# VectorE adds the bias table and the mask to the attention scores; expert 0 of the gated layers is computed in split products like the others, with the first two experts' weights split by GpSimd

**Trace summary.** How to read it: one execution, slowest core, us unless ns; L and a number is a source line. 1 busy time by engine, 2 the same in 40 slices (tenths; PEclk the granted TensorE clock), 3 DMA queues, 4 the chain that set the end, 5 groups by cost and what they waited for, 6 DMA issues and landing times. The chain is left out here.

```text
span 594.2 us, 12003 instructions; the slowest of 8 cores (583.3 to 594.2 us)
## 1 busy us (share of the span) xinstructions
PE 564.6 (95%) x4564; PEld 463.2 (78%) x4564; DVE 383.4 (65%) x827; ACT 353.1 (59%) x760; POOL 66.7 (11%) x75
## 2 busy tenths in 40 slices
PE   6999899999999999798999999999998999999986
PEld 5777799986644444586789999997888999997764
DVE  4678646568899995106466688745455778745566
ACT  3455666742567768443556777643558788853460
POOL 0485454301000000000000000000000000000020
PEclk8999999999999999799999899999998999999997
DMA  8883100007820000019615865442006646100000
GB/s 217 266 247 102 43 1 2 2 21 249 260 86 1 2 2 2 0 48 318 180 40 161 269 214 208 143 145 88 2 0 202 225 152 226 50 2 1 2 0 18
DMA packets 44230, 62.31 MB, mean 105 GB/s; under 512 B 7727, under 2 KB 37260, under 8 KB 43982
## 3 DMA queue, kind: packets, MB, share of 16 engines
q1 hardware_dynamic: 44174, 61.56, 32.7%
HBM read 57.83 MB, written 5.03 MB: 106 GB/s over the span
## 5 line engine op out<-in xcount | busy, mean ns | idle before, releaser
L2169 DVE TENSOR_REDUCE self_mp<-ps 128x1 f32<-128x512 f32 x128 | 81.3, 685 | 5.6 <-PE ps L2036 2.9
L1640 DVE TENSOR_TENSOR f_hl<-ps,f_hh 128x256 fp32r<-128x256 f32 x112 | 47.5, 424 | 53.9 <-ACT ps L1592 47.6
L2141 ACT ACTIVATE self_pr<-ps 128x1024 f32<-128x1024 f32 x64 | 65.4, 1025 | 26.2 <-PE ps L2102 26.2
L1482 PE MATMUL ps<-f_xh,f_w1h 128*128 128x256 f32 x224 | 65.8, 294 | 0.0
L1482 PE MATMUL ps<-f_w2h,f_hh 128*128 128x256 f32 x224 | 64.8, 289 | 0.0
L1484 PE MATMUL ps<-f_xh,f_w1l 128*128 128x256 f32 x224 | 64.6, 288 | 0.0
L1483 PE MATMUL ps<-f_xl,f_w1h 128*128 128x256 f32 x224 | 64.6, 288 | 0.0
L1483 PE MATMUL ps<-f_w2l,f_hh 128*128 128x256 f32 x224 | 64.5, 288 | 0.0
L1484 PE MATMUL ps<-f_w2h,f_hl 128*128 128x256 f32 x224 | 64.4, 287 | 0.0
L1482 PEld LDWEIGHTS ps<-f_xh,f_w1h 128*128 128x128 f32 x224 | 44.2, 197 | 0.5 <-issue 0.3
L1483 PEld LDWEIGHTS ps<-f_xl,f_w1h 128*128 128x128 f32 x224 | 44.3, 198 | 0.2
(11 more groups left out here) (381 smaller groups left out, 1280.0 us busy)
## 6 DMA issues: line engine op xcount, KB each, us to landing
raw<-in_f_w SPq DMA_DIRECT2D x38, 1024.0 KB, 9.1
raw<-in_fa_w SPq DMA_DIRECT2D x2, 1024.0 KB, 12.8
self_kk<-self_keys SPq DMA_DIRECT2D x1, 2048.0 KB, 13.8
bias_table<-bias_by_offset SPq DMA_DIRECT2D x2, 616.0 KB, 8.4
x_tok<-in_x_rows SPq DMA_DIRECT2D x4, 256.0 KB, 6.3
square_a_sb<-in_square_a SPq DMA_DIRECT2D x1, 1024.0 KB, 8.6
rows_a<-in_rows_a SPq DMA_DIRECT2D x1, 1024.0 KB, 12.1
square_slots<-in_square_s SPq DMA_DIRECT2D x1, 1024.0 KB, 13.6
```

Of the source, the lines that this page charges most:

```text
L1482: pe.matmul(out, st_h, mv_h, start=first, stop=False, skip_group_check=True)
L1640: dve.tensor_tensor(hl[:, f % RING, :], full, hh[:, f % RING, :].bitcast(F32), ALU.subtract).then_inc(h_split, 1)
L2141: act.activation(pr[:, step // 2 % 2, :, heads[0]:heads[0] + 2, :].rearrange("p k h q -> p h k q"), m.ps[:, 2 * (step % 2):2 * (step % 2) ...
L2169: dve.tensor_reduce(mp[:, g % 2, i, j, half:half + 1], source, AX, ALU.max).then_inc(misc_free, 1)
```

**Timings so far.**

| | before |
|---|---|
| median time, 3 runs | 601.75 us |
| the profiled execution's own time | 596.35 us |
| its span (slowest core, core 4) | 594.2 us |
| spans of the 8 cores | 583.3 to 594.2 us |
| TensorE busy | 564.6 us, 95% |
| VectorE busy | 383.4 us, 65% |
| ScalarE busy | 353.1 us, 59% |
| GpSimd busy | 66.7 us, 11% |
| granted clock, span's mean on core 4 | 0.971 |

**Reference program.**

```python
# attention of layer 2 (letter c in the kernel), 16 heads of 16
scores = einsum('bhtd,bhsd->bhts', q, k) + bias          # bias from a table by relative position
weights = softmax(scores)
# attention of layer 3 (letter d)
att = einsum('bhtd,bhsd->bhts', q, k) * (1.0 / sqrt(D))
att = softmax(where(mask == 0, -inf, att))
# gated layer f1: all 8 experts for every row, top 4 weighted
h = gelu(einsum('bsd,edh->bseh', x, up_w))                # 256 -> 1024, 8 experts
out = sum over the top 4 of weight * einsum('bseh,ehd->bsed', h, down_w)
# gated layer f2: the same with silu, biases, a two-layer router and the top 2
h = silu(einsum('nd,edh->enh', xt, we1) + be1)
y = xt + einsum('ne,end->nd', w, einsum('enh,ehd->end', h, we2) + be2)
```

**Change tried.** In attentions c and d the product by the identity is dropped and VectorE adds the bias table or the mask row to the scores before the maximum; TensorE now waits for this addition, and not for the subtraction, before it overwrites a scores bank. In b, c and d ScalarE copies all 8 heads of a transposed unit, where in c and d VectorE had copied 4 of them. In both gated layers expert 0 is computed in three fp32r products too. GpSimd rounds and splits the weights of experts 0 and 1, beginning at the start of the region; ScalarE and VectorE do so from expert 2 on. VectorE splits the layer's input before the first expert, and the router's operations of f2 move from expert 1 to expert 0.

```diff
-    low_heads = 8 if adjust == "replace" else 4
+    low_heads = 4 if by_chunks else 8
...
             if n >= 2:
-                pe.wait_ge(s_sub, n - 1)
+                pe.wait_ge(adjusted if adjust else s_sub, n - 1)
...
-                if adjust == "keep":
-                    mm = pe.matmul(to, m.ident[:, :], low[:, :, :].rearrange("p h s -> p (h s)"), start=False, stop=True)
-                if adjust == "bias":
-                    head = hv * part + 4 * j
-                    mm = pe.matmul(to, m.ident[:, :], bias_t[:, i, head:head + 4, :].rearrange("p h s -> p (h s)"), start=False, stop=True)
...
+            if adjust == "keep":
+                dve.tensor_tensor(s4, source, low[:, :].unsqueeze(1).unsqueeze(1).broadcast_to([P, nj, 4, S2]), ALU.add).then_inc(adjusted, 1)
+            if adjust == "bias":
+                head = hv * (n % nr)
+                dve.tensor_tensor(s4, source, by_bank(bias_t[:, i, head:head + hv, :]), ALU.add).then_inc(adjusted, 1)
+            if adjust:
+                dve.wait_ge(adjusted, n + 1)
                 source = s4
...
             for k in range(KD):
-                if e == 0:
-                    mm = pe.matmul(m.ps[:, f % RING, 0:TB], raw1(0)[:, k, at_f], src[:, k, :], start=k == 0, stop=k == KD - 1)
-                else:
-                    s = nth(e) % slots
-                    mm = three(m.ps[:, f % RING, 0:TB], w1h[:, s, k, at_f], w1l[:, s, k, at_f], xh[:, k, :], xl[:, k, :], k == 0, k == KD - 1)
+                mm = three(m.ps[:, f % RING, 0:TB], w1h[:, s, k, at_f], w1l[:, s, k, at_f], xh[:, k, :], xl[:, k, :], k == 0, k == KD - 1)
...
-            if t == NF + 5 and rows is not None:
+            if t == 5 and rows is not None:
                 routing.turn.tensor(pe)
...
-    gates_at = NF + 2
+    gates_at = 2
...
-                if e + 1 < n_exp:
+                if AHEAD <= e + 1 < n_exp:
                     high_of(e + 1, f)
...
+    def gpsimd(pool):
+
+        for e in range(AHEAD):
+            m.landed(pool, first + e)
+            for q in range(PIECES):
+                pool.tensor_copy(piece1(w1h[:, e], q), piece1(raw1(e), q)).then_inc(ahead1, 1)
+                pool.wait_ge(ahead1, PIECES * e + q + 1)
+                pool.tensor_tensor(piece1(w1l[:, e], q), piece1(raw1(e), q), piece1(w1h[:, e], q).bitcast(F32), ALU.subtract).then_inc(w1_split, 1)
+            for q in range(PIECES):
+                pool.tensor_copy(piece2(w2h[:, e], q), piece2(raw2(e), q)).then_inc(ahead2, 1)
+                pool.wait_ge(ahead2, PIECES * e + q + 1)
+                pool.tensor_tensor(piece2(w2l[:, e], q), piece2(raw2(e), q), piece2(w2h[:, e], q).bitcast(F32), ALU.subtract).then_inc(w2_split, 1)
...
+        src_ready(dve, TB)
+        dve.tensor_copy(xh[:, :, :], src[:, :, :]).then_inc(src_high, 1)
+        dve.wait_ge(src_high, 1)
+        dve.tensor_tensor(xl[:, :, :], src[:, :, :], xh[:, :, :].bitcast(F32), ALU.subtract).then_inc(src_split, 1)
+        if logits_first:
+            routing.logits.vector(dve)
         for e in range(n_exp):
             for f in range(NF):
                 J = e * NF + f
...
+                full = m.ps[:, f % RING, 0:TB]
+                dve.wait_ge(h_raw, J + 1)
...
+                dve.tensor_tensor(hl[:, f % RING, :], full, hh[:, f % RING, :].bitcast(F32), ALU.subtract).then_inc(h_split, 1)
...
-            r.run([xc, hidden, Part(gpsimd=keep), f2, exponentials_table(), f2_b2, prefetch("r"), prefetch("d")])
+            r.run([xc, hidden, f2, Part(gpsimd=keep), exponentials_table(), f2_b2, prefetch("r"), prefetch("d")])
```

More of the change, by code:

```diff
@@ L252, in cross_attention @@
         adj, = r.semaphores(name, ["adj"])
-    if adjust == "replace":
-        replaced, = r.semaphores(name, ["replaced"])
+    if adjust:
+        adjusted, = r.semaphores(name, ["adjusted"])
     def sb(nm, shape, dt=F32):
@@ L279, in cross_attention @@
         keep = sb("keep", [P, S2])
-        low = sb("low", [P, 4, S2])
+        low = sb("low", [P, S2])
         keep_c = sb("keep_c", [S2, 1])
@@ L325, in scores_of @@
                 to = m.ps[:, 2 * (n % 2) + j, 0:4 * S2]
-                added = adjust in ("keep", "bias")
                 mm = pe.matmul(to, qT[:, fb, i * P:(i + 1) * P], k_diag[:, fb, h:h + 4, :].rearrange("p h s -> p (h s)"),
-                               start=True, stop=not added)
-                if adjust == "keep":
-                    mm = pe.matmul(to, m.ident[:, :], low[:, :, :].rearrange("p h s -> p (h s)"), start=False, stop=True)
-                if adjust == "bias":
-                    head = hv * part + 4 * j
-                    mm = pe.matmul(to, m.ident[:, :], bias_t[:, i, head:head + 4, :].rearrange("p h s -> p (h s)"), start=False, stop=True)
+                               start=True, stop=True)
             mm.then_inc(s_full, 1)
@@ L365, in units_tensor @@
         pe.wait_ge(val_set, 2 + share)
-        if adjust == "keep":
-            pe.wait_ge(adj, 3)
         for n in range(NU + LAG + 1):
@@ L487, in masks @@
             dve.wait_ge(adj, 2)
-            dve.tensor_scalar(low[:, :, :], keep[:, :].unsqueeze(1).broadcast_to([P, 4, S2]), -1.0, BIG, ALU.add, ALU.mult).then_inc(adj, 1)
+            dve.tensor_scalar(low[:, :], keep[:, :], -1.0, BIG, ALU.add, ALU.mult).then_inc(adj, 1)
+            dve.wait_ge(adj, 3)
         if adjust == "replace":
@@ L514, in soft @@
             if adjust == "replace":
-                dve.tensor_tensor(s4, source, cap[:, i:i + 1, :].unsqueeze(1).broadcast_to([P, nj, 4, S2]), ALU.min).then_inc(replaced, 1)
-                dve.wait_ge(replaced, n + 1)
+                dve.tensor_tensor(s4, source, cap[:, i:i + 1, :].unsqueeze(1).broadcast_to([P, nj, 4, S2]), ALU.min).then_inc(adjusted, 1)
+            if adjust == "keep":
[3 more added lines that the diff above has]
+                dve.tensor_tensor(s4, source, by_bank(bias_t[:, i, head:head + hv, :]), ALU.add).then_inc(adjusted, 1)
+            if adjust:
+                dve.wait_ge(adjusted, n + 1)
                 source = s4
@@ L1419, in experts_by_position, with gated_experts @@
     return Part(result, sync, tensor, vector, scalar)
-def gated_experts(r, m, name, src, src_ready, x, x_ready, n_exp, func, b1, routing, logits_first=False, rows=None, rows_ready=always, room=None):
+def gated_experts(r, m, name, src, src_ready, x, x_ready, n_exp, func, b1, routing, logits_first=False, rows=None, rows_ready=always):
     TC = TB // P
@@ L1434, in gated_experts @@
     names = ["w1_high", "w2_high", "w1_split", "w2_split", "src_high", "src_split", "h_full", "h_raw", "h_high",
-             "h_split", "y_step", "y_evac", "shifts", "shifted", "w2_last"]
+             "h_split", "y_step", "y_evac", "shifts", "shifted", "w2_last", "ahead1", "ahead2"]
     first = NETS.index((name, 0))
     (w1_high, w2_high, w1_split, w2_split, src_high, src_split, h_full, h_raw, h_high,
-     h_split, y_step, y_evac, shifts, shifted, w2_last) = r.semaphores(name, names)
+     h_split, y_step, y_evac, shifts, shifted, w2_last, ahead1, ahead2) = r.semaphores(name, names)
     def sb(nm, shape, dt=F32):
         return r.buffer(f"{name}_{nm}", shape, dt)
-    split = range(1, n_exp)
-    slots = 2
+    slots = AHEAD = 2
     xh, xl = sb("xh", [P, KD, TB], F32R), sb("xl", [P, KD, TB], F32R)
@@ L1447, in gated_experts @@
     w2h, w2l = sb("w2h", [P, slots, NF, D], F32R), sb("w2l", [P, slots, NF, D], F32R)
-    whole = room[1][:, 0:RING * TB].rearrange("p (r q) -> p r q", r=RING)
     hh, hl = sb("hh", [P, RING, TB], F32R), sb("hl", [P, RING, TB], F32R)
@@ L1463, in piece2 @@
         return w[:, q * (NF // PIECES):(q + 1) * (NF // PIECES), :]
-    def nth(e):
-        return e - 1
     def sync(sp):
@@ L1472, in sync @@
             if next_in_slot(first + e) < len(NETS):
-                if e == 0:
[L1474 to L1477, removed]
+                sp.wait_ge(w1_split, PIECES * (e + 1))
+                sp.wait_ge(w2_split, PIECES * (e + 1))
                 m.send_for(sp, next_in_slot(first + e))
@@ L1488, in intermediate @@
             at_f = slice(f * P, (f + 1) * P)
[L1489 to L1492, removed]
+            if J == 0:
                 pe.wait_ge(src_split, 1)
-                pe.wait_ge(w1_split, PIECES * (nth(e) + 1))
+            if f == 0:
+                pe.wait_ge(w1_split, PIECES * (e + 1))
             if J >= RING:
-                pe.wait_ge(h_raw, min(J - RING + 1, NF))
-            if J - RING >= NF:
-                pe.wait_ge(h_split, J - RING + 1 - NF)
+                pe.wait_ge(h_split, J - RING + 1)
@@ L1499, in intermediate @@
+            s = e % slots
             for k in range(KD):
-                if e == 0:
-                    mm = pe.matmul(m.ps[:, f % RING, 0:TB], raw1(0)[:, k, at_f], src[:, k, :], start=k == 0, stop=k == KD - 1)
-                else:
-                    s = nth(e) % slots
```

(56 more changed lines are left out.)

**After the run.** Run time went down by 1.3%.

The change takes 594.02 us (median of 4 runs, 593.42 to 594.70) where the kernel before takes 601.7 us: a ratio of 0.9874 with a 95% interval of 0.986 to 0.9887, or 7.7 us less. Run again side by side with the kernel before on another chip, where its mean granted clock was 0.99 instead of about 0.967, it took 587.31 us against 591.8 us: 0.9914, interval 0.9894 to 0.9934, or 4.5 us less. The profiled execution of the change took 593.42 us, its slowest core 591.6 us.

A forecast was written before the change was run, and what follows sets the result against it. TensorE, busy 95% of the span, was taken to bound the kernel. Savings of 1.9 (f1), 3.2 (f2) and 2.2 us (attentions) sum to 7.3 us; less about half a microsecond for clock, 595.0 us, range 591.5 to 598.5 us.

The forecast's parts named there:

- That TensorE bounds the gated layers and a split step takes 1.44 us: Gated layers: TensorE runs without a gap once the first steps are over; a step of split products takes 1.44 us.
- Attention, 1.1 us each in c and d: Attentions c and d: subtractions at the 7.1 us pace of b, not 8.0 us, and an earlier first unit; 1.1 us each.
- f1, 1.9 us less: Gated layer f1: first product to step 11 falls from 17.73 to about 15.8 us, the start staying exposed; 1.9 us less.
- f2, 3.2 us less: Gated layer f2: router in expert 0, idle 1.92 us before the gates' transpose becomes about 1.1, cheaper steps; 3.2 us less.
- That TensorE never waits for GpSimd, whose 30 us of splitting start 30 us ahead: Gated layers: splitting two experts takes 30 us, starts about 30 us before the first product; expert 1 needed 12 us later.
- the way to end slower: Beside the attentions, GpSimd's splitting slows VectorE's 0.8 us operations: 604 us; chance of slower by over 0.2%: 0.06.
- Granted clock, half a microsecond the other way: Whole span: denser fp32r work may cost granted clock (0.971 over the span), taking about half a microsecond off the gain.

The follow-up runs named there:

- the attention part alone: Only the attention edits against the kernel before, gated layers unchanged and GpSimd idle beside the attentions: 586.3, 587.1 and 590.1 us against 591.4 us.

**Why the prediction was right in its time, and where its steps were off.**

The prediction was 595.0 us, that is 6.7 us less, and 594.02 us were measured. The total is near, the terms are not all: at one granted clock the predicted work is worth about half of what was forecast.

The main cause of the faster kernel is work taken off the path of two stages, read from cores at full granted clock: attention d, in which the mask is added (the float32 product by the identity dropped), went from 31.2 to 29.5 us, and gated layer f2 (split products in expert 0, the router moved there) from 103.2 to 101.0 us. In attention c, where the bias table is added, the same edits brought nothing, because GpSimd, which splits weights during those microseconds, slows VectorE; in gated layer f1 they brought 0.1 us, because the cheaper products left waits bare at its start, of which GpSimd makes 1.0 us. What GpSimd's splitting costs by itself: the kernel before, with GpSimd's splitting added and its results unused, took 594.5 us where it takes 591.8 us.

- *That TensorE bounds the gated layers and a split step takes 1.44 us.* Right; after the start it ran so in both kernels.
- *Attention, 1.1 us each in c and d, read from the pace of the subtractions in attention b, which already has the new form.* Too small, and blind to GpSimd. With the attention part alone, c went from 29.4 to 27.7 us and d from 31.2 to 29.6 us: 1.2 and 1.0 us of it before the last subtraction starts, as forecast, and 0.6 us in each behind it, which the sum had left at nothing. In the whole change d kept its gain (29.5 us), c kept nothing, and b got 0.4 us longer. So 2.2 us were forecast and 1.3 us came.
- *f1, 1.9 us less.* This step failed: the runs show 0.1 us (98.1 to 98.0 us). Two things were wrong. The 17.73 us from its first product to the start of step 11, from which it started, came from core 4, whose clock was 0.91 in the second half of that stretch; on core 1, at full clock, the same eleven steps took 313.60 - 296.65 = 16.95 us. And the first output product came 5.4 us after the router's first product instead of the 4.4 us that follow from the forecast (0.9 us to the layer's first product, as before, and 3.5 us), because the split of the input took 0.98 us instead of 0.69 us and the router's subtraction 0.86 us instead of 0.17 us, both beside GpSimd. In a run in which GpSimd split one expert only, and was done by then, it was 4.4 us. A saving of 2.3 us in products met 2.1 us of new exposed start.
- *f2, 3.2 us less.* Right in mechanism, too large: 2.2 us. The wait for the transpose of the router's gates fell from 1.9 to 1.4 us, not to 1.1, and the first product waits 0.4 us for the split of the input. What the moved router and what the cheaper products give was not run apart.
- *That TensorE never waits for GpSimd, whose 30 us of splitting start 30 us ahead.* Its pieces were in time, though on core 4 they took from 268.3 to 303.0 us, 35 us; but it was taken to mean that GpSimd costs nothing. The slower VectorE operations were named only as the way to end slower. With the splitting added to the kernel before, and nothing computed from it, the time rose by 2.7 us. "GPSIMD Engine Reference" of the Trainium skill, section 8, has the rule by which the operations in danger could have been marked in the diff; the rows agree with it (from 800 to 926 ns with two SBUF inputs, 799 ns with one in PSUM).
- *Granted clock, half a microsecond the other way.* Not settled. Where the change was first timed its runs had mean clocks of 0.957 to 0.978 and f1 took 102.8 us at 0.91 (core 4); on the other chip, with 0.99, f1 took 98.0 us. The difference between the kernels was 7.7 us in the first place and 4.5 us in the second, and the intervals don't meet (at most 0.9887 against at least 0.9894). For the timed runs of before in the first place no clock is on record, so that the other 3 us are clock is likely but not shown.

So terms of 1.9 (f1), 3.2 (f2) and 2.2 us (the attentions) became 0.1, 2.2 and 1.3 us at equal clock, 3.6 us in all, and the closeness of 594.02 to 595.0 us is in part luck.

**What to carry to other kernels.**

Work moved to an idle GpSimd is priced by what VectorE does meanwhile, not by whether its results are in time: look through VectorE's operations of those microseconds, and count as slower each that has two SBUF inputs, and the scalings and casts from SBUF to SBUF (here the maximum over a tile in SBUF and all that read PSUM kept their time). In attention c it cost 1.7 us with the new form, in which VectorE sets the pace, and 1.2 to 1.5 us with the old. When a stage's work gets cheaper, ask what its cost was hiding: the slow first products of f1 covered a table load, two activations and a subtraction, and the faster ones left 1.44 us of it bare. And before two profiles of an 8-core kernel are subtracted, compare the profiled time with the median, and take each stage from cores with the same granted clock.

**What the runs showed of the hardware.**

- VectorE beside GpSimd: the 128x616 product by the head rows in c, both inputs in SBUF, took 1529 ns on average instead of 795 ns, and a 128x256 scaling up to 1.34 us instead of 0.41 us, ending 0.14 us after GpSimd's running operation; a 128x616 addition of PSUM and SBUF kept its 793 ns, and a maximum over 128x616 in SBUF its 795 ns. GpSimd's own cast of 128x512 rose from 610 ns to 771 and 888 ns on average.
- The delay follows the overlap. In c of the change (core 3 on the second chip) a subtraction with two SBUF inputs starts 0.24 us before GpSimd's operation ends and takes 0.10 us longer than its 0.80 us, and GpSimd's next cast takes 1.18 us instead of 0.61 us, ending 0.47 us after that subtraction. It looks as if each waits for the other's end, and not as if both ran slower side by side; no run isolates it.

```profile
406.39 1.27 POOL L1578 TENSOR_TENSOR f_w2l<-raw,f_w2h 128x512 fp32r<-128x512 f32 x1
...
407.42 0.90 DVE L519 TENSOR_TENSOR xc_sc<-xc_sc,xc_mx 128x616 f32<-128x616 f32 x1
...
407.61 1.18 POOL L1576 CAST f_w2h<-raw 128x512 fp32r<-128x512 f32 x1
```

- The granted clock of one kernel differs between chips and runs by far more than this change is worth: the same change took 594.0 us at about 0.967 and 587.3 us at 0.99, and f1 alone 102.8 us at 0.91 and 98.0 us at 1.00.
